# First attention on one core: turned scores, and operand strips filled by permutation products on TensorE

### Which function is being tuned?

```python
# x: (16, 256, 128) f32; first attention: 16 heads of 8 columns
def attn(x, w_qkv, w_out):
    q, k, v = split_heads(x @ w_qkv)                   # (b, 16, 256, 8)
    scores = einsum('bhsd,bhtd->bhst', q, k) / sqrt(8)
    out = einsum('bhst,bhtd->bhsd', softmax(scores), v)
    return merge_heads(out) @ w_out
x = x + layernorm(attn(layernorm(x)))                  # the part that the change touches
x = x + layernorm(ffn(layernorm(x)))                   # causal attention of 16 heads of 64, then 8 experts
```

### Which lines change?

Scores are computed twice: once with queries on the partitions (`a_rows`), only for the row maxima, and once with keys on the partitions (`a_columns`), so that the exponentials come out turned and need no turning or copy. The maxima are split in two parts, turned on TensorE, and put by two DMAs each half batch into two further rows of the query operand, against rows of ones in the key operand, so the product itself subtracts them. Parts are now two in fp32r, three products of parts (24 rows) per head, and four heads lie in four strips of 32 partitions; the strips are filled by products with permutation matrices (`a_strips`) and copied by ScalarE (`a_strips_out`), with no trip through DRAM. Heads go in pairs: one maximum and one exponential are over 128 x 1024. Row scores use two pairs of PSUM banks; turned scores and strips share one pair, in the order of `turns`. All other small products of the stage share one bank (MB). The loop over batches is unrolled; the layer norm of x and the residual addition move to GpSimd, the normalization of the output to ScalarE.

```diff
-PART_PAIRS = ((0, 0), (1, 1), (0, 1), (1, 0), (0, 2), (2, 0))
+PART_PAIRS = ((0, 0), (0, 1), (1, 0))
...
-        bank = [ctx.enter_context(nc.psum_tensor(f"bank{i}", [P, 512], F32)) for i in range(8)]
+        twin = [ctx.enter_context(nc.psum_tensor(f"twin{i}", [P, 1024], F32)) for i in range(3)]
+        bank = [twin[i // 2][:, i % 2 * 512:(i % 2 + 1) * 512] for i in range(6)]
+        bank += [ctx.enter_context(nc.psum_tensor(f"bank{i}", [P, 512], F32)) for i in range(6, 8)]
...
-        parts = shared[:, 3072:3072 + 3 * S].bitcast(BF16).rearrange("p (r s) -> p r s", r=3)
-        rest = shared[:, 3840:3840 + 2 * S]
+        parts = over("parts", shared_at + 2048 * 4, [P, 2, 2 * S], F32R)
...
+        NBUF = 4
+        STRIPS = 4
+        STRIP = P // STRIPS
+        SROWS = len(PART_PAIRS) * D1
+        MROWS = SROWS + 2
...
+        stk = over("stk", work_at, [P, NBUF, 2, H1 // 4, S], F32R)
...
+        turns = [(b, kind, k) for b in range(-2, NB) for kind, k in (("c", 0), ("c", 1), ("c", 2), ("c", 3), ("s", 0), ("c", 4),
+                                                                    ("c", 5), ("s", 1), ("c", 6), ("c", 7))
+                 if (kind == "c" and b >= 0) or (kind == "s" and b + 2 < NB)]
+        turn_of = {(b + 2 * (kind == "s"), kind, k): u for u, (b, kind, k) in enumerate(turns)}
...
+            def max_rows(n, half):
+                sp.wait_ge(a_nmT, 2 * n + half + 1)
+                for part in range(2):
+                    dst = stk[SROWS + part:P:STRIP, n % NBUF, 0, half * 2:half * 2 + 2, :].bitcast(F32)
+                    src = nmT[part * 4 * GH:(part + 1) * 4 * GH, half, :]
+                    sp.dma_start(dst, src).then_inc(a_mr[half], 16)
...
+            def a_max_parts(n, half):
+                pool.wait_ge(a_max, n * NP + 4 * half + 4)
+                if n >= 1:
+                    pool.wait_ge(a_nm_ps, 2 * n - 1 + half)
+                m = 4 * GH
+                nc.gpsimd.tensor_tensor(nmp[:, half, 0:m], nm[:, half, :], one[:, :].broadcast_to([P, m]), ALU.mult).then_inc(a_nmh, 1)
+                pool.wait_ge(a_nmh, 2 * n + half + 1)
+                nc.gpsimd.tensor_tensor(nmp[:, half, m:2 * m], nm[:, half, :], nmp[:, half, 0:m], ALU.subtract).then_inc(a_nmp, 1)
...
+            for b in range(-1, NB):
+                if b + 1 < NB:
+                    a_max_parts(b + 1, 0)
+                if b + 3 < NB:
+                    a_norm_x(b + 3)
+                if b >= 1:
+                    a_add_y(b - 1)
+                if b + 1 < NB:
+                    a_max_parts(b + 1, 1)
...
+        SR2, ST1 = twin[1:3], twin[0]
+        MB, OB = bank[6], bank[7]
...
+            def a_rows(n, k):
+                pe.wait_ge(a_exp, turn_of[n, "s", k // 4] + 1)
+                if n * NP + k >= 2:
+                    pe.wait_ge(a_max, n * NP + k - 1)
                 for i in range(ST):
-                    q_at = (b % 2) * STK + (k * S + i * P)
-                    k_at = (b % 2) * STK + (H1 + k) * S
-                    last = nc.tensor.matmul(SB[score_bank(k)][:, i * S:(i + 1) * S], stk[0:KROWS, ds(q_at, P)],
-                                            stk[0:KROWS, ds(k_at, S)], start=True, stop=True)
+                    for t in range(2):
+                        j = 2 * (k % 2) + t
+                        last = nc.tensor.matmul(SR2[k % 2][:, t * 512 + i * S:t * 512 + (i + 1) * S],
+                                                head(n % NBUF, 0, k // 2, j, SROWS, i * P, P),
+                                                head(n % NBUF, 1, k // 2, j, SROWS, 0, S), start=True, stop=True)
                 last.then_inc(a_s, 1)
 
...
+            def a_columns(n, k):
+                u = turn_of[n, "c", k]
+                if k % 4 == 0:
+                    pe.wait_ge(a_mr[k // 4], 32 * (n + 1))
+                if u >= 1:
+                    pe.wait_ge(a_exp, u)
+                for i in range(ST):
+                    for t in range(2):
+                        j = 2 * (k % 2) + t
+                        last = nc.tensor.matmul(ST1[:, t * 512 + i * S:t * 512 + (i + 1) * S],
+                                                head(n % NBUF, 1, k // 2, j, MROWS, i * P, P),
+                                                head(n % NBUF, 0, k // 2, j, MROWS, 0, S), start=True, stop=True)
+                last.then_inc(a_st, 1)
+
+            def a_strips(n, half):
+                u = turn_of[n, "s", half]
+                pe.wait_ge(a_parts, n + 1)
+                if n == 0:
+                    pe.wait_ge(s_sel, 6)
+                if u >= 1:
+                    pe.wait_ge(a_exp, u)
+                for a in range(2):
+                    for part in range(2):
+                        for t in range(2):
+                            q = slice((2 * half + t) * STRIP, (2 * half + t + 1) * STRIP)
+                            last = nc.tensor.matmul(ST1[:, t * 512 + a * S:t * 512 + (a + 1) * S],
+                                                    sel[q, 2 * a + part, :], parts[q, part, a * S:(a + 1) * S],
+                                                    start=(part == 0), stop=(part == 1))
+                last.then_inc(a_st, 1)
+
+            def a_turn_max(n, half):
+                pe.wait_ge(a_nmp, 2 * n + half + 1)
+                if n + half >= 1:
+                    pe.wait_ge(a_nmT, 2 * n + half)
+                nc.tensor.transpose(OB[0:8 * GH, 0:P], nmp[:, half, :].bitcast(F32), ident[:, :]).then_inc(a_nm_ps, 1)
...
+            def a_values(n, g):
                 if g == 0:
-                    pe.wait_ge(a_v, b + 1)
-                if g >= 1 or not first:
-                    pe.wait_ge(a_onat, b * NG + g)
-                pe.wait_ge(a_pT, b * (H1 // 2) + (g + 1) * (GH // 2))
-                pe.wait_ge(a_pTs, b * (H1 // 2) + (g + 1) * (GH // 2))
+                    pe.wait_ge(a_v, n + 1)
+                if n * NG + g >= 1:
+                    pe.wait_ge(a_onat, n * NG + g)
+                pe.wait_ge(a_nmT, min(2 * NB, 2 * n + (2, 3, 3, 4)[g]))
+                pe.wait_ge(a_exp, turn_of[n, "c", 2 * g + 1] + 1)
                 for j in range(ST):
                     for t in range(GH):
                         h = g * GH + t
-                        last = nc.tensor.matmul(OG[t * VW:(t + 1) * VW, :], vaug[:, j, h, :], probT[:, h % (2 * GH), j, :],
+                        last = nc.tensor.matmul(OG[t * VW:(t + 1) * VW, :], vaug[:, n % 2, j, h, :], probT[:, h % (2 * GH), j, :],
                                                 start=(j == 0), stop=(j == ST - 1))
...
+            for half in range(2):
+                a_strips(0, half)
+            for b in range(-1, NB):
+                for k in range(NP):
+                    if b >= 0:
+                        a_columns(b, k)
+                    if b + 1 < NB:
+                        a_rows(b + 1, k)
+                    if k in (3, 5) and b + 2 < NB:
+                        a_strips(b + 2, (k - 3) // 2)
+                    if k == 0:
+                        if b >= 1:
+                            a_turn_outputs(b - 1, 2)
+                        if b >= 0:
+                            a_turn_max(b, 1)
+                        if b + 2 < NB:
+                            a_project_qk(b + 2)
+                    if k == 1 and b >= 1:
+                        a_values(b - 1, 3)
+                    if k == 2:
+                        if b >= 1:
+                            a_turn_outputs(b - 1, 3)
+                        if b + 1 < NB:
+                            a_project_v(b + 1)
+                    if k == 3 and b >= 1:
+                        a_turn_onat(b - 1)
+                    if k == 4:
+                        if b >= 0:
+                            a_turn_outputs(b, 0)
+                        if b + 1 < NB:
+                            a_turn_max(b + 1, 0)
+                        if b >= 1:
+                            a_project_out(b - 1)
+                    if k == 6 and b >= 0:
+                        a_turn_outputs(b, 1)
+                    if k == 7 and b + 3 < NB:
+                        a_turn_x(b + 3)
+                    if k >= 3 and k % 2 == 1 and b >= 0:
+                        a_values(b, (k - 3) // 2)
+            a_turn_outputs(NB - 1, 2)
+            a_values(NB - 1, 3)
+            a_turn_outputs(NB - 1, 3)
+            a_turn_onat(NB - 1)
+            a_project_out(NB - 1)
...
+            pe.wait_ge(a_yn, NB)
+            pe.wait_ge(a_exp, NB * NP)
...
+            def a_exp_of(n, k):
+                u = turn_of[n, "c", k]
+                act.wait_ge(a_st, u + 1)
+                if k % 2 == 0 and n * NG + k // 2 >= 2:
+                    act.wait_ge(a_pv, n * NG + k // 2 - 1)
+                slot = 2 * k % (2 * GH)
+                nc.scalar.activation(probT[:, slot:slot + 2, :, :].rearrange("p h j s -> p (h j s)"), ST1[:, :], ACT.Exp
+                                     ).then_inc(a_exp, 1)
+
+            def a_strips_out(n, half):
```

(221 more changed lines are left out.)

276 lines of the change are left out of this document (72 added, 204 removed).

### What does the profiler show before the change?

The page is one execution under the profiler, slowest core; times in us unless marked ns, Lnnn a source line. Parts: engine busy times, 40 slices in busy tenths (PEclk is TensorE's granted clock), DMA queues, the critical chain, the costliest instruction groups (busy, mean ns, idle before and its releaser), DMA issues.

```text
span 1514.1 us, 31474 instructions
## 1 busy us (share of the span) xinstructions
PE 1395.4 (92%) x9254; PEld 997.5 (66%) x9254; DVE 1135.0 (75%) x4287; ACT 1171.8 (77%) x3138; POOL 419.1 (28%) x446
## 2 busy tenths in 40 slices
PE   1898988988899999999999999999979999999994
PEld 1666665666566666666666666666668777777783
DVE  2799888888677776777777777767635888888886
ACT  1788887888698888888888888888747777777772
POOL 3010010110033333333333333333313332333323
PEclk9999999999899999999999999999979999999997
DMA  5434434446000000000000000000013112112210
GB/s 94 60 50 48 57 53 46 57 53 96 21 8 8 6 1 7 7 7 7 7 7 7 0 7 7 7 7 0 1 34 81 43 50 55 53 43 52 56 29 14
DMA packets 57837, 47.24 MB, mean 31 GB/s; under 512 B 3580, under 2 KB 48182, under 8 KB 57782
## 3 DMA queue, kind: packets, MB, share of 16 engines
q1 hardware_dynamic: 57782, 46.58, 17.5%
HBM read 38.04 MB, written 8.52 MB: 31 GB/s over the span
## 4 chain that ended last, share of the span: by engine, by line
PE 66%; issue 15%; DMA 6%; DVE 5%; POOL 3%; ACT 2%; SPq 2%; POOLq 0%; DVEq 0%; ACTq 0%
PE bank L772 10%; PE bank L783 9%; PE bank L648 7%; PE bank L678 7%; PE bank L668 7%; PE bank L638 5%; DMA work<-qk_parts 5%; PE bank L691 4%; PE bank L629 4%; PE bank L659 4%; PE bank L630 4%; PE bank L657 4%; SPq L256 2%; POOL shared L335 1%; DVE hid_lo L1290 1%
## 5 line engine op out<-in xcount | busy, mean ns | idle before, releaser
L358 POOL TENSOR_TENSOR shared<-shared,rblk 128x384 f32<-128x384 f32 x256 | 212.2, 829 | 489.6 <-DVE rblk L1201 489.6
L870 ACT ACTIVATE shared<-bank,nmax 128x256 f32<-128x256 f32 x512 | 217.0, 488 | 39.0 <-DVE nmax L1104 38.1
L1004 ACT ACTIVATE bank<-bank,vcols 128x512 f32<-128x512 f32 x256 | 171.5, 670 | 83.3 <-PE bank L772 81.7
L1104 DVE TENSOR_REDUCE nmax<-bank 128x2 f32<-128x512 f32 x256 | 174.7, 683 | 53.9 <-PE bank L511 53.7
L1290 DVE TENSOR_TENSOR hid_lo<-bank,hid_hi 128x512 fp32r<-128x512 f32 x256 | 166.3, 686 | 64.3 <-ACT hid_hi L1011 59.3
L521 PE MATMUL bank<-ident,shared 128*128 128x128 f32 x1024 | 161.2, 281 | 9.3 <-ACT hTres L849 8.8
L1206 DVE COPY shared<-bank 128x384 f32<-128x384 f32 x256 | 142.1, 555 | 35.2 <-PE bank L668 35.1
L1011 ACT CAST hid_hi<-bank 128x512 fp32r<-128x512 f32 x256 | 147.6, 614 | 0.0
L380 POOL TENSOR_TENSOR acc<-acc,rr 128x512 f32<-128x512 f32 x56 | 72.9, 1302 | 263.5 <-DVE rr L1307 263.5
L511 PE MATMUL bank<-work 96*128 (+1 forms) x512 | 102.1, 281 | 39.4 <-DMA work<-qk_parts 27.1
L668 PE MATMUL bank<-ident,shared 128*128 128x128 f32 x768 | 133.4, 283 | 3.2 <-POOL shared L358 1.8
(11 more groups left out here) (155 smaller groups left out, 3221.0 us busy)
## 6 DMA issues: line engine op xcount, KB each, us to landing
work<-gates_t SPq DMA_DIRECT2D x64, 256.0 KB, 3.3
work<-qk_parts SPq DMA_DIRECT2D x192, 64.0 KB
qk_parts<-shared SPq DMA_DIRECT2D x16, 384.0 KB, 2.5
fin<-in_L_ffn_w SPq DMA_DIRECT2D x16, 256.0 KB, 2.8
xres<-in_L_attn_x SPq DMA_DIRECT2D x4, 512.0 KB, 6.5
out<-fin SPq DMA_DIRECT2D x8, 256.0 KB, 2.5
wqkvo<-in_L_ffn_Wq SPq DMA_DIRECT2D x1, 512.0 KB, 8.7
wqkvo<-in_L_ffn_Wk SPq DMA_DIRECT2D x1, 512.0 KB, 9.9
```

The costliest lines, as they stand in the source:

```text
L358: nc.gpsimd.tensor_tensor(pr, pr, rblk[:, p % 2, t, :].unsqueeze(2).broadcast_to([P, 3, P]), ALU.mult).then_inc(b_pn, 1)
L870: last = nc.scalar.activation(prob[:, k % 4, i, :], SB[score_bank(k)][:, i * S:(i + 1) * S], ACT.Exp, bias=nmax[:, k % 4, i:i + 1], scale=1.0)
L1004: nc.scalar.activation(HB[c][:, :], HB[c][:, :], ACT.Gelu_apprx_tanh, bias=vcols[:, b1_at:b1_at + 1], scale=1.0).then_inc(c_gelu, 1)
L1104: nc.vector.tensor_reduce(nmax[:, k % 4, :], SB[score_bank(k)][:, :].rearrange("p (i t) -> p i t", i=ST), X_AXIS, ALU.max, negate=True).th ...
```

### How fast was the old version?

| | us |
|---|---|
| median of 3 runs | 1509.64 |
| lowest, highest | 1506.76, 1509.73 |
| profiled execution: its time, its span | 1515.89, 1514.1 |
| busy in the span: PE, DVE, ACT, POOL | 1395.4, 1135.0, 1171.8, 419.1 |
| stretch 172-304 us (132 us, first attention): PE, DVE, ACT, POOL | 116.4, 114.7, 110.8, 13.2 |
| stretch 500-1090 us (590 us): PE, DVE, ACT, POOL | 590.0, 422.4, 488.4, 216.6 |

### Faster or slower?

Slower: a run takes 7.3% more time than it did.

The kernel after takes 1619.89 us (median of 4 runs, 1615.59 to 1627.78) against 1508.71 us for the kernel before (4 runs). The ratio is 1.0728, 95% interval 1.0696 to 1.0760: 111 us slower. The forecast was 1504 us, between 1470 and 1535.

What follows compares the result with a forecast made beforehand. In the first attention a serial chain between PE and ACT was to set 23.1 us per batch. 14 batches lose 7 us, the last two win 10, the start about 6, the drain costs 4: 1504 us, between 1470 and 1535.

Steps and rivals of the forecast that it cites:

- The sum of a batch at the high clock: First attention, one batch: exponentials, gaps and strip copies in one serial chain, 22.3 us before any allowance for a lower clock.
- eight exponentials: ACT's exponentials of 128x1024 in a batch of the first attention: about 1.2 us each, 9.6 us together.
- six gaps between them: Between exponentials, PE's group and hand-overs, at least about 0.6 us: five make 3.5 us, one with output normalization 1.4.
- two strip turns: Gaps where ACT copies the group's output before the strips, and the next scores come after: 4.0 and 3.8 us.
- five ordinary ones: Five gaps between exponentials without strips or normalization, some with a small ACT copy: 3.5 us together.
- the one with the output's normalization: The gap between two exponentials in which the output is also normalized: 1.4 us per batch.
- the term for the clock: First attention: PE idle more often, so 0.8 us per batch added for a lower granted clock, giving 23.1 us.
- The strongest way to slower: First attention's clock stays low, chain products nearly twice as long: some 25 us per batch, 1532 us; slower had chance 0.42.
- The earlier start: Start of first attention: first scores no longer wait for a DMA until 38.90 us, saving about 6 us.
- The gain of the last two batches: End of first attention: the last two batches lack strips or row scores and win 10 us.
- the cost of the drain: First attention: the drain costs 4 us more.
- ScalarE's order in the strip steps: ACT copies the group's output before the strips, waiting for a value product of 1.07 us, then copying 0.4 us.

### Why was the prediction wrong?

The main cause of the measured outcome is TensorE's granted clock. In the first attention it is at 0.50 (1.2 GHz) most of the time: 0.57 on average over 140-400 us, where the kernel before had 0.98. A batch takes 32.44 us at 0.50, and 30.0 us on average, against 22.57 us before. 14 batches of 7.4 us are 104 us; the first attention took 102 us longer in the two profiled executions, and the medians differ by 111 us. It is shown from the other side too: with 11 products per batch that nobody reads, put where TensorE waits, the clock was 0.97 and the kernel took 1530.86 us instead of 1619.89 (the kernel before 1510.76 us beside it). And with 8 of them a batch wholly at 2.4 GHz took 22.07 us: at the high clock a batch of the new form costs no more than one of the old.

Point by point:

- The sum of a batch at the high clock was right, in part by luck. The prediction counted eight exponentials, six gaps between them and two strip turns (the gaps in which the strips are filled and copied) to 22.3 us; measured were 22.07 us, with 8 added products in it. Eight exponentials were put at 9.6 us and took 8.2, 1.02 us each; the rows that the estimate names give 488 + 3 x (587 - 402) = 1043 ns by themselves. The gaps made up for it: five ordinary ones took 3.9 us and not 3.5, the one with the output's normalization 1.6 and not 1.4, the strip turns 4.4 and 3.9 us and not 4.0 and 3.8.
- The step that failed is the term for the clock: "PE is now idle more often and I add 0.8 for a lower granted clock: 23.1 us per batch." That term measured 7.7 us on average (30.0 against 22.3) and 10.1 us in a batch wholly at the low level (32.44 against 22.3). The direction was in the text, the size was off by a factor of ten, and nothing was given from which 0.8 was worked out.
- The strongest way to slower was also named rightly, "the granted clock staying low", and priced too low, at 25 us per batch and 1532 us. That price doubled only the products that stood on the chain at 2.4 GHz. At 1.2 GHz the products that had been hidden behind an exponential of 1.02 us (row scores, values at 1.94 us, turns, projections) last longer than it, and come onto the chain themselves: PE was busy 26.90 us of 32.44. From the batch of 22.07 us to that of 32.44 us the two strip turns, whose products stand on the chain at either clock, grew from 8.3 to 11.9 us, but the five ordinary gaps from 3.9 to 10.6 us. So 6.7 of the 10.4 us come from gaps that the price took as short.
- The work on ScalarE and VectorE fell, as the change means (to 14.8 and 13.5 us per batch from 18.7 and 19.5), and brought nothing here, with TensorE busy for 26.90 us.
- The earlier start, put at about 6 us, was right: the first exponential began at 34.67 us instead of 40.32. The gain of the last two batches and the cost of the drain were not measured apart.

The single pair of banks, which turned scores and strips share, is the second cause. With two pairs for them and one for the row scores, and nothing else changed, the kernel took 1505.75 us instead of 1619.89. Most of this is not a higher clock. A batch wholly at 1.2 GHz took 26.30 us with two pairs and 32.44 us with one; at mean clocks of 0.64 and 0.70, 23.9 and 27.1 us; at 2.4 GHz 19.27 and 22.07 us (both with 8 products added that nobody reads, in different places). So the waits that the pair makes cost 2.8 us per batch at the high clock and 6.1 us at the low one. The clock was 0.65 over 140-400 us with two pairs against 0.57, in one profiled execution each, so the exchange did not bring it back. Both together, two pairs and 8 added products, took 1461.53 us, 3.6% less than the kernel before.

The page "TensorE: Matmul & The Clock Gate" of the Trainium skill, section "A second HAM failure mode: psum-queue depth-cycling", says of another kernel that a TensorE which idles a little between groups, while it cycles through PSUM, has its clock go back and forth between the two levels. This trace agrees as to the going back and forth: the mean granted clock was 0.50 in one batch and 0.70 in another with the same 172 instructions, and 0.57 over 140-400 us, where only the two levels 0.5 and 1.0 were granted. That the small waits are its reason is not shown here: with two pairs one batch stayed at 0.50 though TensorE was counted busy for 25.61 of its 26.30 us, and with one pair and 8 added products a batch ran at 1.00 with 19.22 of 22.07 us busy.

Not the cause: computing the scores twice. With three quarters of the row scores left out the kernel took 1623.72 us, in one run, and a batch wholly at 1.2 GHz only 1.07 us less. ScalarE's order in the strip steps is a part: with the strips emptied first it took 1572.49 us, in one run.

Left open: why the clock stays low in some batches and rises in others. The same 172 instructions ran with 10.24 us at the high level in one batch and with none in others, and no run here says what decides it. Nor does any run tell the added products' filling of waits from their shape: they are 128x128 by 128x256, where the scores stand on 24 or 26 partitions and the strips on 32. Products of the small shape, put into the same waits, were not tried.

### What carries over to other kernels?

Where a change takes work from TensorE, or puts a wait for another engine after each of its groups, cost the stage a second time with every product at 1.2 GHz, also those that are now hidden, and take the other engine's time as the bound only if it still is in that sum. A new form that is level with the old one at the high clock has everything to lose there. When the profile shows a lower granted clock, add work that nobody reads in the waits as a test: if the kernel gets faster, the clock is the cause. A second buffer that lets TensorE run ahead is worth trying beside it, since it takes away the waits themselves, which cost most at the low clock; here a buffer of the row scores was better spent on the turned scores.

### What did the runs show of the hardware?

- TensorE could be counted busy for most of a batch at 1.2 GHz and stay there. In the window 265.19-297.63 us the profile counts it busy for 26.90 of 32.44 us at 0.50, and in a batch of the kernel with two pairs for 25.61 of 26.30 us at 0.50, while the kernel before was busy 20.56 of 22.57 us at 1.00. The view of waits gives TensorE's products only these five waits in the window 265.19-297.63 us (us in total, times, longest):

```profile
PE twin L550 <- ACT stk L943: 3.1, 2, 1.6
PE twin L566 <- ACT hTres L936: 1.6, 2, 0.8
PE bank L510 <- ACT tmp L926: 0.8, 1, 0.8
```

- More work raised the clock: 0.57 over 140-400 us in the kernel after, 0.91 with 8 added products per batch, 0.97 with 11. Less work did not: 0.53 with a quarter of the row scores. Over the whole execution that is 0.867 against 0.869 to 0.881 in four runs, so hardly below.
- The clock in the page can read high where it was low: before the first record it is counted as full. In the kernel after the batch from 66.21 to 98.65 us reads 1.00 and took 32.44 us.
- In the kernel with 8 added products one short low stretch, over a single strip turn, cost a batch 1.5 us: 23.57 us with it, 22.07 us without, with the same 188 instructions on PE.
